# First loads and bias-row work reordered, zero matmuls left out, all queues in a new order

## What was changed

1. ScalarE's queue, which issues the load of adj and adj transposed, the bias rows and the bias columns, first waits for the first half of the `Wfuse` load. The bias rows come in one load in place of two, ahead of the columns.
2. The matmul for the row sums of adj moves from `fuse_layer_1` to `sum_squares`, the copy of its result to `norm_square`, and GpSimd's `split_rows` ahead of the first `rstd`. GpSimd makes its constants before `causal`.
3. All 40 zero matmuls, their tile and its memset are left out.
4. The order strings of TensorE, ScalarE, VectorE and GpSimd are new ones; the operations in them are the same but for the fills.

```diff
 TENSOR = """
-    first_fill:0 fuse:0 keys:0 sum_squares:0 fuse:1 values:0 squaring:0 scores:0 keys:1 values:1 squaring:1 scores:1
-    sum_diagonal:2 keys:2 squaring:2 squaring:3 turn_probs:0 squaring:4 fuse_layer_1:0 scores:2 sum_diagonal:5 mix:0
+    fuse:0 keys:0 fuse:1 values:0 sum_squares:0 scores:0 keys:1 values:1 scores:1 squaring:0 squaring:1 keys:2
+    turn_probs:0 fuse_layer_1:0 sum_diagonal:2 scores:2 mix:0 squaring:2 turn_probs:1 keys:3 squaring:3 values:2
...
-    state_products:12 token_products:7 state_products:7 token_products:14 fill_products:9 token_products:9
-    token_products:16 state_products:16 fill_products:11 token_products:11 state_products:11 token_products:18
+    state_products:12 token_products:7 state_products:7 token_products:14 token_products:9 token_products:16
+    state_products:16 token_products:11 state_products:11 token_products:18 state_products:18 token_products:13
...
-    t_mask:3 t_keys:0 t_queries:0 t_turn_h:2 t_scores:0 t_spread:1 t_project:1 t_values:0 t_fill:4 t_mask:4
-    t_turn_h:3 t_fill:5 t_mask:5 t_mask:6 t_turn_x1:1 t_queries:1 t_spread:2 t_keys:1 t_project:2 t_mask:7
+    state_products:21 t_turn_x1:0 t_mask:0 t_mask:1 t_mask:2 t_mask:3 t_queries:0 t_keys:0 t_turn_h:2 t_scores:0
+    t_spread:1 t_project:1 t_turn_h:3 t_values:0 t_turn_x1:1 t_mask:4 t_mask:5 t_mask:6 t_mask:7 t_queries:1
...
 VECTOR = """
-    idle:0 copy_fused:0 symmetric:0 masks:0 norm_square:0 copy_fused:1 first_power:0 add_rows:0 keep_square:0
-    biased:0 row_max:0 keep_square:1 add_diagonal:2 biased:1 invert_trace:2 row_max:1 keep_square:2 keep_square:3
+    copy_fused:0 copy_fused:1 symmetric:0 masks:0 norm_square:0 add_rows:0 biased:0 row_max:0 first_power:0
+    keep_square:0 biased:1 keep_square:1 add_diagonal:2 invert:0 row_max:1 invert_trace:2 copy_fused_1:0
...
 GPSIMD = """
-    causal:0 constants:0 root:0 rstd:0 rstd:1 split_rows:0 rstd:2 rstd:3 rstd:4 rstd:5 rstd:6 rstd:7 t_rstd0:0
-    t_rstd1:0 m_skip:0 t_rstd0:1 t_rstd1:1 t_rstd0:2 t_spread_inv:0 t_rstd1:2 t_rstd0:3 m_skip:1 m_skip:2 m_skip:3
+    constants:0 causal:0 root:0 split_rows:0 rstd:0 rstd:1 rstd:2 rstd:3 rstd:4 rstd:5 rstd:6 rstd:7 t_rstd0:0
+    t_rstd0:1 t_rstd1:0 t_rstd1:1 t_rstd0:2 t_rstd0:3 t_spread_inv:0 t_rstd1:2 t_rstd2:0 t_rstd1:3 t_spread_inv:1
...
 def setup_scalar(act, a, t, s):
+    act.wait_ge(s["fuse_loaded"][0], 16)
     act.dma_start(t["adjs"][:, :, :], a["adjs"]).then_inc(s["adj_loaded"], 16)
+    act.dma_start(t["brow"][0:1, 0:6, :], a["brow"].rearrange("(a j) n -> a j n", a=1)).then_inc(s["rows_loaded"], 16)
     act.dma_start(t["cols"][:, :], a["cols"]).then_inc(s["rows_loaded"], 16)
-    brow = a["brow"].rearrange("(a j) n -> a j n", a=1)
-    act.dma_start(t["brow"][0:1, 0:5, :], brow[:, 0:5, :]).then_inc(s["rows_loaded"], 16)
-    act.dma_start(t["brow"][0:1, 6:7, :], brow[:, 5:6, :]).then_inc(s["rows_loaded"], 16)
...
-def fill(nc, t, bank, count):
-    for _ in range(count):
-        nc.tensor.matmul(bank, t["idle"][:, 0, :], t["idle"][:, :, :], start=True, stop=True)
...
         nc.tensor.matmul(b_eig[:, 2, 0:1], t["ones"][:, :], t["sums"][:, 0:1], start=True, stop=True) \
             .then_inc(s["squares_summed"], 1)
+        nc.tensor.matmul(b_eig[0:1, 3, :], t["ones"][:, 0:1], t["adjT"], start=True, stop=True).then_inc(s["squares_summed"], 1)
...
-        nc.tensor.matmul(b_rows[0:1, 3, :], t["ones"][:, 0:1], t["adjT"], start=True, stop=True)
...
-        dve.wait_ge(s["squares_summed"], 1)
+        dve.wait_ge(s["squares_summed"], 2)
         vec.tensor_scalar(t["stat"][:, 0:1], b_eig[:, 2, 0:1], 4e-30, None, ALU.add).then_inc(s["sums_ready"], 1)
+        vec.tensor_copy(t["brow"][0:1, 6, :], b_eig[0:1, 3, :]).then_inc(s["sum_copied"], 1)
```

More of the change, by code:

```diff
@@ L79 @@
 TENSOR = """
-    first_fill:0 fuse:0 keys:0 sum_squares:0 fuse:1 values:0 squaring:0 scores:0 keys:1 values:1 squaring:1 scores:1
-    sum_diagonal:2 keys:2 squaring:2 squaring:3 turn_probs:0 squaring:4 fuse_layer_1:0 scores:2 sum_diagonal:5 mix:0
-    squaring:5 turn_probs:1 values:2 mix:1 squaring:6 keys:3 squaring:7 values:3 scores:3 turn_probs:2
-    sum_diagonal:8 turn_x:4 squaring:8 mix:2 scores:4 squaring:9 turn_probs:3 squaring:10 values:4 turn_x:5
-    sum_diagonal:11 mix:3 squaring:11 turn_probs:4 scores:5 squaring:12 values:5 turn_x:6 mix:4 scores:6
@@ L85 @@
[L85 to L89, removed]
@@ L100 @@
[L100 to L104, removed]
@@ L105 @@
-    m_up:1 m_down:0 m_down:1 m_turn:3 m_up:2 m_up:3 m_turn:4 m_down:2 m_turn:5 m_down:3 m_up:4 m_up:5 m_down:4
-    m_down:5 m_turn:6 m_turn:7 m_up:6 m_up:7 m_down:6 m_down:7
+    fuse:0 keys:0 fuse:1 values:0 sum_squares:0 scores:0 keys:1 values:1 scores:1 squaring:0 squaring:1 keys:2
+    turn_probs:0 fuse_layer_1:0 sum_diagonal:2 scores:2 mix:0 squaring:2 turn_probs:1 keys:3 squaring:3 values:2
+    squaring:4 mix:1 values:3 scores:3 sum_diagonal:5 turn_probs:2 squaring:5 squaring:6 mix:2 squaring:7
@@ new lines @@
+    turn_x:4 turn_probs:3 sum_diagonal:8 scores:4 mix:3 squaring:8 turn_x:5 values:4 squaring:9 scores:5
+    squaring:10 turn_probs:4 values:5 turn_x:6 sum_diagonal:11 mix:4 squaring:11 scores:6 squaring:12
+    turn_probs:5 values:6 mix:5 turn_x:7 squaring:13 turn_probs:6 scores:7 sum_diagonal:14 mix:6 squaring:14
+    spread_1:0 values:7 squaring:15 turn_probs:7 squaring:16 mix:7 project_1:0 spread_1:1 spread_2:0 project_1:1
+    project_2:0 spread_2:1 spread_1:2 project_2:1 token_products:0 sum_diagonal:17 squaring:17 project_1:2
@@ new lines @@
+    squaring:18 token_products:2 squaring:19 spread_2:2 spread_1:3 sum_diagonal:20 token_products:4 squaring:20
+    project_1:3 squaring:21 token_products:6 squaring:22 spread_2:3 project_2:2 project_2:3 state_products:6
+    sum_diagonal:23 token_products:1 squaring:23 token_products:3 squaring:24 token_products:8 squaring:25
+    token_products:10 state_products:10 rayleigh_product:0 token_products:5 token_products:12 rayleigh_sums:0
+    state_products:12 token_products:7 state_products:7 token_products:14 token_products:9 token_products:16
@@ new lines @@
+    state_products:16 token_products:11 state_products:11 token_products:18 state_products:18 token_products:13
+    state_products:13 token_products:20 state_products:20 token_products:15 t_turn_h:0 token_products:17
+    state_products:17 t_turn_h:1 token_products:19 t_spread:0 t_project:0 state_products:19 token_products:21
+    state_products:21 t_turn_x1:0 t_mask:0 t_mask:1 t_mask:2 t_mask:3 t_queries:0 t_keys:0 t_turn_h:2 t_scores:0
+    t_spread:1 t_project:1 t_turn_h:3 t_values:0 t_turn_x1:1 t_mask:4 t_mask:5 t_mask:6 t_mask:7 t_queries:1
@@ new lines @@
+    t_spread:2 t_keys:1 t_project:2 t_values:1 t_turn_probs:0 t_turn_probs:1 t_turn_probs:2 t_turn_probs:3
+    t_scores:1 t_turn_inv:0 t_mix:0 t_turn_x1:2 t_spread:3 t_out:0 t_queries:2 t_keys:2 t_values:2 t_project:3
+    t_mask:8 t_mask:9 t_mask:10 t_mask:11 t_turn_probs:4 t_turn_probs:5 t_turn_probs:6 t_turn_probs:7 t_scores:2
+    t_turn_inv:1 t_mix:1 t_turn_x1:3 t_out:1 t_keys:3 t_queries:3 t_values:3 t_mask:12 t_mask:13 t_mask:14
+    t_mask:15 t_turn_probs:8 t_turn_probs:9 t_turn_probs:10 m_turn:0 t_turn_probs:11 t_turn_inv:2 t_scores:3
@@ L107 @@
+    t_mix:2 m_turn:1 t_out:2 t_turn_probs:12 t_turn_probs:13 t_turn_probs:14 t_turn_probs:15 t_turn_inv:3
+    t_mix:3 m_up:0 t_out:3 m_up:1 m_turn:2 m_down:0 m_down:1 m_turn:3 m_up:2 m_up:3 m_turn:4 m_down:2 m_down:3
+    m_turn:5 m_up:4 m_up:5 m_turn:6 m_down:4 m_turn:7 m_up:6 m_down:5 m_up:7 m_down:6 m_down:7
 """
 SCALAR = """
-    copy_keys:0 copy_values:0 copy_keys:1 exps:0 exps:1 copy_keys:2 copy_values:1 copy_probT:0 copy_probT:1
-    copy_values:2 exps:2 copy_keys:3 normalise_a:0 copy_probT:2 copy_xT:4 copy_values:3 high_W:0 exps:3 slopes:4
@@ L111 @@
[L111 to L129, removed]
+    copy_keys:0 copy_values:0 copy_keys:1 exps:0 copy_values:1 copy_keys:2 copy_probT:0 exps:1 exps:2 copy_probT:1
@@ new lines @@
+    copy_values:2 copy_keys:3 normalise_a:0 copy_probT:2 exps:3 copy_xT:4 copy_probT:3 copy_values:3 normalise_a:1
+    slopes:4 copy_xT:5 exps:4 normalise_a:2 copy_values:4 slopes:5 copy_probT:4 copy_values:5 copy_xT:6
+    normalise_a:3 exps:5 slopes:6 copy_probT:5 exps:6 copy_xT:7 copy_values:6 copy_probT:6 normalise_a:4 slopes:7
+    exps:7 high_W:0 copy_values:7 copy_probT:7 high_W:1 copy_m1:0 normalise_a:5 copy_m1:1 high_W:2 high_W:3
+    normalise_a:6 relu_2:0 copy_m1:2 relu_2:1 gates:0 tanh_cell:0 normalise_a:7 gates:2 tanh_cell:2 copy_m1:3
@@ new lines @@
+    split_high:6 gates:4 tanh_cell:4 relu_2:2 relu_2:3 gates:6 gates:1 tanh_cell:1 tanh_cell:6 gates:3 split_high:10
+    gates:8 tanh_cell:8 split_high:12 tanh_cell:3 split_high:7 gates:10 gates:5 tanh_cell:10 gates:12 tanh_cell:5
+    tanh_cell:12 gates:7 tanh_cell:7 split_high:16 gates:14 tanh_cell:14 gates:9 tanh_cell:9 split_high:11
+    split_high:13 split_high:18 split_high:20 gates:16 tanh_cell:16 gates:11 gates:18 tanh_cell:11 tanh_cell:18
```

(113 more changed lines are left out.)

49 lines of the change are left out of this document (3 added, 46 removed).

## The program it belongs to

```python
x = layernorm(x + attention(x, adj, Wqkv, Wo))         # causal, adj added to the scores
x = layernorm(x + graph_attention(x, adj, W, a))       # leaky slopes, softmax over neighbours
x = layernorm(x + gcn_then_lstm(x, adj, ...))          # 2 graph convolutions, LSTMs over windows of 1 to 4 tokens
x = layernorm(x + transformer(x, L=adj, adj, ...))     # Laplacian over its largest eigenvalue, 4 heads, MLP
```

## The kernel as it stood

| | before |
|---|---|
| median of 3 runs | 249.34 us (249.16 to 250.38) |
| the profiled execution, its own time | 249.07 us |
| span of its slowest core (7) | 247.3 us |
| spans of all cores | 242.2 to 247.3 us |
| mean granted clock of all cores | 0.965 to 0.981 |
| busy: TensorE, VectorE, ScalarE, GpSimd | 215.5, 180.5, 168.7, 49.5 us |
| zero matmuls (L421) | 40, 11.7 us busy |

### Its profile

The page is one execution under the profiler, slowest core; times in us unless marked ns, Lnnn a source line. Parts: engine busy times, 40 slices in busy tenths (PEclk is TensorE's granted clock), DMA queues, the critical chain, the costliest instruction groups (busy, mean ns, idle before and its releaser), DMA issues.

```text
span 247.3 us, 4807 instructions; the slowest of 8 cores (242.2 to 247.3 us)
## 1 busy us (share of the span) xinstructions
PE 215.5 (87%) x1468; PEld 167.4 (68%) x1468; DVE 180.5 (73%) x663; ACT 168.7 (68%) x460; POOL 49.5 (20%) x69
## 2 busy tenths in 40 slices
...
DMA packets 6861, 7.22 MB, mean 29 GB/s; under 512 B 1202, under 2 KB 5811, under 8 KB 6580
## 3 DMA queue, kind: packets, MB, share of 16 engines
...
...
## 4 chain that ended last, share of the span: by engine, by line
PE 50%; DVE 20%; ACT 16%; issue 7%; DMA 3%; POOL 2%; POOLq 0%; ACTq 0%; DVEq 0%; SPq 0%
PE bank L1068 8%; ACT raw L1320 7%; PE bank L1043 4%; PE bank L1021 3%; PE bank L1023 3%; PE bank L1022 3%; DMA x<-in_xT_dram 3%; PE bank L664 3%; PE bank L540 3%; DVE mlp_st L294 2%; PE bank L700 2%; ACT gate L1085 2%; PE bank L421 2%; ACT res L1356 2%; DVE val L1607 2%
## 5 line engine op out<-in xcount | busy, mean ns | idle before, releaser
L1085 ACT ACTIVATE gate<-bank,cols 128x512 f32<-128x512 f32 (+2 forms) x78 | 40.5, 561 | 10.6 <-PE bank L1068 8.7
L1490 POOL TENSOR_TENSOR tr_rstd<-tr_var,half 128x4 f32<-128x4 f32 x12 | 12.7, 1062 | 116.3 <-DVE tr_var L309 116.3
L1068 PE MATMUL bank<-state,raw 128*128 128x256 f32 (+2 forms) x96 | 28.4, 439 | 0.1
L1021 PE MATMUL bank<-token_high,W_high 128*128 128x256 f32 (+2 forms) x60 | 22.6, 377 | 1.1 <-ACT gate L1085 1.1
L1320 ACT ACTIVATE raw<-bank,tr_top 128x128 f32<-128x128 f32 x64 | 22.5, 407 | 0.0
L1068 PEld LDWEIGHTS bank<-state,raw 128*128 128x128 f32 x96 | 17.5, 189 | 6.7 <-issue 2.9
L1022 PE MATMUL bank<-token_high,W_low 128*128 128x256 f32 (+2 forms) x60 | 19.7, 328 | 0.0
L1023 PE MATMUL bank<-token_low,W_high 128*128 128x256 f32 (+2 forms) x60 | 19.6, 327 | 0.0
L832 POOL TENSOR_TENSOR rstd<-var,half 128x4 f32<-128x4 f32 x8 | 8.1, 1016 | 44.7 <-DVE var L309 44.7
L1099 ACT ACTIVATE gate<-cell 128x512 f32<-128x512 f32 (+2 forms) x22 | 11.1, 511 | 7.6 <-DVE cell L1132 6.3
L1320 ACT ACTIVATION_READ_ACCUMULATOR raw<-bank,tr_top 128x1 f32 x64 | 15.9, 248 | 0.0
...
## 6 DMA issues: line engine op xcount, KB each, us to landing
...
bg<-bpart SPq DMA_DIRECT2D x9, 0.5 KB, 1.7
```

The costliest lines, as they stand in the source:

```text
L1021: nc.tensor.matmul(bank(t, k, b, g), t["W_high"][:, q, g, :], high, start=True, stop=False)
L1068: nc.tensor.matmul(bank(t, k, b, g), t["raw"][:, 1, q * GATES + g, :], view(L["state"], k, b), start=False, stop=True) \
L1085: nc.scalar.activation(view(L["gate"][g], k, b), bank(t, k, b, g), ACT.Tanh if g == G else ACT.Sigmoid, bias=t["cols"][:, q * GATES + g:q ...
L1490: nc.gpsimd.tensor_tensor(rs[:, :], var[:, :], t["half"][:, :], ALU.pow).then_inc(s["norms"][n]["rstd_ready"], 1)
```

## Expected

TensorE was taken to set the pace up to 140 us, ScalarE's exponentials later. Gains of 0.5 (start), 1.5 (row work) and 1.3 (fills) make 3.3 us, less 1 for reordered queues: 2.3, so 247.0 us, range 243.5 to 251.5.

## On the chip

Run time stayed within half a per cent, up by 0.5%.

| | before | after |
|---|---|---|
| median of 20 runs each | 250.05 us | 250.94 us |
| the profiled execution, its own time | 249.07 us | 253.19 us |
| span of its slowest core | 247.3 us (core 7) | 251.3 us (core 6) |
| spans of all cores | 242.2 to 247.3 us | 244.1 to 251.3 us |

The ratio of after to before is 1.005, 95% interval 1.0032 to 1.0068: slower by half a per cent. In some executions of either kernel the cores of one die or both ran at a mean granted clock of 0.80 to 0.87 and the time was 264 to 275 us (one of the 20 of after); the ratios leave these out.

A forecast was written before the change was run, and what follows sets the result against it.

The forecast's parts named there:

- Leaving out the fills: LSTM and transformer: fills with no wait behind them give back 1.0 us and 0.3 us, a gain of 1.3 us.
- The way to the other side: 165 to 172 us: clock may halve, following 4 us of work doubles, about 251.0 us; slower by over 0.5% 0.24.
- The fills at the start: Start: without the nine first zero matmuls little is lost; only the first product runs cold.
- The transposed x: Start: the x tile the first keys wait for lands 0.7 us earlier with the adjacency load held back.
- The row work: GpSimd's bias-row operations, moved ahead of the first rstd, no longer slow VectorE's two normalisations: gain 1.5 of 2 us.
- Start: Up to the first products: earlier x tile, little lost without the first zero matmuls; gain 0.5 us.
- what the queues give back: All engines: the reordered queues can give back something, 1 us set against the gain.

## Review

### Why the prediction was wrong

The main cause of the measured 250.94 us is the missing zero matmuls (the fills), above all those of the transformer. The changed kernel with all 40 put back took 248.36 us, with the twelve of the transformer alone 249.70 us, and the old kernel without its 40 took 253.59 us against 249.98. Without them TensorE's clock falls to half on all eight cores at 165 to 175 us, just ahead of dense work, and ScalarE's exponentials get their scores later: from the first exponential to the first gelu 52.7 to 54.4 us pass on the eight cores, 51.8 with the fills. The forecast was a gain of 2.3 us; measured was a loss of 0.9.

- Leaving out the fills was counted as a gain of 1.3 us (1.0 in the LSTM, 0.3 in the transformer), with nothing in the sum for the clock. This step failed, by sign. Leaving them out costs 2.6 us in the new order and 3.6 in the old. In the transformer it loses 0.9 to 2.6 us by core, where 0.3 was to come back. In the LSTM it gives back 0.6 us, not 1.0, on the four cores whose clock holds (55.4 us for the stage, 56.0 with its fills), and loses 0.9 us on the four where it falls (56.9). The eight fills there were read rightly as standing in for a wait: it is now 1.93 us long, and the product behind it starts next to no earlier.
- The way to the other side was named: TensorE at 5.4 of 7 us from 165 to 172 us, of which fills 1.7, the clock to half, and about 251.0 us. The clock did fall there, with the queries at 1.91 us in place of 1.10. That its time is met so closely is in part luck: it took 2.3 us of gain less 4 for the slow stretch, and from the second turn of x1 to the keys behind it the slow stretch on core 0 took 6.03 us, against 3.42 with the transformer's fills: 2.6 us lost, and by the stage from exponential to gelu no core lost more. It was given a chance of 0.24, and the order strings already spoke for more: all four masks stand behind the turn of x1 in the new one, so that nothing was left for the wait, which became 3.47 us in one piece.
- The fills at the start were said to do little, since the clock fell in spite of them. That was read from core 7, the slowest. Six of the eight cores had kept it: their first two keys took 1.10 to 1.16 us, against 1.78 and 1.79 on cores 7 and 0, whose granted clock was 0.72 from 8 to 20 us. With the later fills in place, those at the start bring the LSTM's first product on its state from 83.4 to 81.9 us on the median core. Yet the price in time is small, as the slowest core decides: the new order with the later fills alone takes 248.76 us, with all of them 248.36, and their intervals overlap. The Trainium skill, page "TensorE: Matmul & The Clock Gate", section "What's actually happening", says that the array's default state is the throttled one and that activity releases it; the traces agree: with no fills at the start, be it the new order with the later ones put back or the old order with none, the first keys took 2.04 to 2.08 us on all eight cores.
- The transposed x was to land 0.7 us earlier. On the slowest core it didn't: the keys start at 7.92 us against 7.93. The earliest core starts them at 4.4 us in place of 5.9, and the slowest decides.
- The row work was right in its mechanism. The pair of normalisations of 2.58 us is back at 0.59 since GpSimd's row operations moved away from it. On the page "SBUF — State Buffer" of the Trainium skill, section "Who interferes with whom", VectorE and GpSimd share one pair of ports under an exclusive lock; that agrees with the pair on VectorE ending at 33.11 + 2.58 = 35.7 us, just behind the 35.6 us at which GpSimd's 1.63 us from 33.98 ended. Its price of 1.5 us was not measured by itself.
- Start, row work and what the queues give back were summed to 1.0 us of gain. With the fills in both kernels it is 249.98 - 248.36 = 1.6 us, without them 253.59 - 250.94 = 2.7 us. With the fills in both it lies ahead of the LSTM, whose first product on its state starts 86.1 - 83.8 = 2.3 us earlier on the slowest core; how it is split between loads, row work and the order strings stays open. Part is given back late: from the first gelu to the end of the core it takes 247.3 - 218.1 = 29.2 us in the old order and 246.0 - 216.0 = 30.0 in the new one.
